# Routing three quarters of the tokens inside the attention stage, and the last chunk's shared-expert jobs behind the expert blocks

### Which function is being tuned?

```python
# E = 8 experts, M = 128, 2 of them per token; shared expert of 2 * 128
logits = (x @ wt.T + repeat(g @ wg.T)) / 2
scores = softmax(logits)
topk_w, topk_idx = top_k(scores, 2)
topk_w = topk_w / (topk_w.sum(-1, keepdims=True) + 1e-20)
gp = leaky(einsum('th,ehm->etm', x, w_gate)); up = einsum('th,ehm->etm', x, w_up)
y_all = einsum('etm,emh->eth', gp * up, w_down)
y = (y_all[topk_idx, arange(T)[:, None], :] * topk_w[..., None]).sum(1)
y = y + leaky(x @ sw_gate) * (x @ sw_up) @ sw_down       # the shared expert
s = y @ w_router                                         # one score per token
sel = top_k(s, 3/4 of the tokens of each batch)
out[sel] = gelu(y[sel] @ w_block); out[others] = y[others]
x = x + out
```

### What was edited?

The routing is split. The first 12 tiles in a new order (tiles 0 to 5 of either batch) are turned, given logits, experts and slots inside the steps of the attention stage, in one bank of the accumulator that is free there; the other four follow in the large stage, between the shared jobs. XS is no longer packed into blocks: each expert has a fixed region of 2176 rows, and tables say at which row a block starts. A first table of 17 blocks can be formed from the full blocks that the first 12 tiles give for certain; a second table has the other 22. SyncE reads each block's row from the table and loads from there; it waits for the 24 stores of the first part before block 0, and for the 8 stores of the second part before block 17. The padding is now 8 DMAs of 128 rows, one behind each expert's last row, instead of one over all of XS. TensorE does 6 of the 8 shared jobs ahead of the expert blocks; the two of the last chunk come behind the last block, and VectorE's part of them, with four score products, lies in the final part. Blocks are signalled in threes.

```diff
+TRIO = 3
+CAP = NTOK + P
+ROOM = 6 * (3 * P + 2) + 3 * D
+GROUPS = [[0, 1, 2, 3], [TB, TB + 1, TB + 2, TB + 3], [4, 5, TB + 4, TB + 5], [6, 7, TB + 6, TB + 7]]
+ORDER = [t for g in GROUPS for t in g]
+NA = 12
+NB1 = -(-(2 * NA * P - E * (P - 1)) // P)
+NB2 = NBK - NB1
...
-        XS = nc.dram_tensor("XS", (NBK * SLOTS, D + 1), F32, kind="Internal").ap()
+        XS = nc.dram_tensor("XS", (E * CAP, D + 1), F32, kind="Internal").ap()
...
+        def tensor_turn(pe, bk, g, k):
+            for i, t in enumerate(GROUPS[g]):
+                mm = pe.transpose(bk[:, i * P:(i + 1) * P], X1[:, t, k * P:(k + 1) * P], ident[:, :])
+            mm.then_inc(m_turn, 1)
+        def tensor_logits(pe, bk, part):
+            for k in range(KD):
+                for g in ((0, 1, 2), (3,))[part]:
+                    mm = pe.matmul(halves(bk[32 * g:32 * g + 32, :]), wt32[:, k, :], columns(g, k), start=k == 0, stop=k == KD - 1)
+            mm.then_inc(m_pe, 1)
+        def tensor_back(pe, bk, part):
+            rows = slice(0, (NA * 32 // 4, P)[part])
+            n = rows.stop
+            pe.wait_ge(m_act, SUMMED[part])
+            for t in range(4):
+                mm = pe.transpose(bk[:, t * n:(t + 1) * n], LT[rows, t * P:(t + 1) * P], ident[rows, rows])
+            mm.then_inc(m_pe, 1)
...
+        def tensor_total(pe, bk, part):
+            pe.wait_ge(m_route, MARKED[part])
+            pe.wait_ge(m_con, EARLIER)
+            pe.matmul(bk[0:NO[part] * E, 0:P], marks(part), ones[:, :], start=True, stop=True).then_inc(m_pe, 1)
+        def tensor_place(pe, bk, part):
+            n = NO[part] * E
+            pe.wait_ge(m_route, TOTALS[part])
+            pe.matmul(bk[:, 2 * P:2 * P + n], upper[:, :], marks(part), start=True, stop=False)
+            pe.matmul(bk[:, 2 * P:2 * P + n], TOT[0:n, :], earlier[0:n, 0:NO[part], :].rearrange("p t e -> p (t e)"),
+                      start=False, stop=True)
+            pe.matmul(bk[:, 3 * P:3 * P + E], TOT[0:n, :], same[0:n, :], start=True, stop=True).then_inc(m_pe, 1)
...
+        def scalar_columns(act, bk, g, k):
+            act.wait_ge(m_turn, 2 * g + k + 1)
+            act.copy(columns(g, k), halves(bk)).then_inc(m_copy, 1)
+        def scalar_logits(act, bk, part):
+            act.wait_ge(m_pe, LOGITS[part])
+            act.wait_ge(m_route, GUIDES)
+            rows = ROWS[part]
+            for h in range(2):
+                ins = act.activation(LT[rows, 2 * h * P:2 * (h + 1) * P], bk[rows, 2 * h * P:2 * (h + 1) * P], ACT.Identity,
+                                     bias=cgs[rows, h:h + 1])
+            ins.then_inc(m_act, 1)
+        def scalar_raise(act, part):
+            act.wait_ge(m_route, SHIFTED[part])
+            ts = slice(LO[part], LO[part] + NO[part])
+            act.activation(L[:, ts, :], L[:, ts, :], ACT.Exp, scale=0.5).then_inc(m_act, 1)
...
+        def vector_slots(dve, chain, bk, part):
+            n = NO[part]
+            ts = slice(LO[part], LO[part] + n)
+            dve.wait_ge(m_pe, PLACES[part])
+            chain(dve.tensor_tensor(SLB[:, ts, :], bk[:, 2 * P:2 * P + n * E].rearrange("p (t e) -> p t e", e=E),
+                                    per_expert(base[:, :], n), ALU.add), True)
+            for k in range(2):
+                chain(dve.tensor_tensor(EQ[:, ts, :], MM[:, k, ts, :], SLB[:, ts, :], ALU.mult), True)
+                chain(dve.tensor_reduce(SF[:, k, ts], EQ[:, ts, :], AX_X, ALU.add), True)
+            dve.tensor_copy(SI[:, :, ts], SF[:, :, ts]).then_inc(m_route, 1)
+            if part == 0:
+                chain(dve.tensor_copy(cA[:, :], bk[:, 3 * P:3 * P + E]), True)
+                chain(dve.tensor_tensor(base[:, :], base[:, :], cA[:, :], ALU.add), True)
+            else:
+                chain(dve.tensor_tensor(base[:, :], base[:, :], bk[:, 3 * P:3 * P + E], ALU.add), True)
+        def bounds(dve, chain, counts, m):
+            chain(dve.tensor_tensor(BEF[:, :, :], tri[0:1, :, :], counts.unsqueeze(1).broadcast_to([1, E, E]), ALU.mult), True)
+            chain(dve.tensor_reduce(bof[:, :], BEF[:, :, :], AX_X, ALU.add), True)
+            chain(dve.tensor_tensor(cum[:, :], bof[:, :], counts, ALU.add), True)
+            chain(dve.tensor_tensor(EBC[:, 0:m, :], cum[:, :].unsqueeze(1).broadcast_to([1, m, E]),
+                                    blk_f[:, 0:m].unsqueeze(2).broadcast_to([1, m, E]), ALU.is_le), True)
+            chain(dve.tensor_reduce(EBF[:, 0:m], EBC[:, 0:m, :], AX_X, ALU.add), True)
+        def vector_first_table(dve, chain):
+            m = NB1
+            dve.wait_ge(m_con, CONSTANTS)
+            chain(dve.tensor_scalar(cum[:, :], cA[0:1, :], -float(P - 1), None, ALU.add), True)
+            chain(dve.tensor_tensor(CMP[:, :, 0:NA], cum[:, :].unsqueeze(2).broadcast_to([1, E, NA]),
+                                    fill_f[:, 0:NA].unsqueeze(1).broadcast_to([1, E, NA]), ALU.is_gt), True)
+            chain(dve.tensor_reduce(full[:, :], CMP[:, :, 0:NA], AX_X, ALU.add), True)
+            bounds(dve, chain, full[:, :], m)
+            chain(dve.tensor_scalar(EBI[:, 0:m], EBF[:, 0:m], float(E - 1), None, ALU.min))
+            chain(dve.tensor_scalar(delta[:, :], full[:, :], -float(P), float(CAP), ALU.mult, ALU.add), True)
+            chain(dve.tensor_tensor(EBC[:, 0:m, :], EBC[:, 0:m, :], delta[:, :].unsqueeze(1).broadcast_to([1, m, E]), ALU.mult), True)
+            chain(dve.tensor_reduce(STF[:, 0:m], EBC[:, 0:m, :], AX_X, ALU.add), True)
+            chain(dve.scalar_tensor_tensor(out=STF[:, 0:m], in0=blk_f[:, 0:m], scalar=float(P), in1=STF[:, 0:m],
+                                           op0=ALU.mult, op1=ALU.add), True)
+            chain(dve.tensor_scalar(used1[:, :], bof[:, :], -1.0, float(NB1), ALU.mult, ALU.add), True)
+            chain(dve.scalar_tensor_tensor(out=used1[:, :], in0=used1[:, :], scalar=0.0, in1=full[:, :],
+                                           op0=ALU.max, op1=ALU.min), True)
+            dve.tensor_copy(STI[:, 0:m], STF[:, 0:m]).then_inc(m_route, 1)
...
+                        if s == 3:
+                            pe.wait_ge(m_route, GUIDES)
+                            pe.wait_ge(s_early, 1)
+                            tensor_turn(pe, psZ, 0, 0)
+                        if s == 4:
+                            pe.wait_ge(m_copy, 3)
+                            tensor_turn(pe, psZ, 1, 1)
+                        if s == 6:
+                            tensor_back(pe, psZ, 0)
...
+                        if s == 3:
+                            pe.wait_ge(m_copy, 1)
+                            tensor_turn(pe, psZ, 0, 1)
+                        if s == 4:
+                            pe.wait_ge(m_copy, 4)
+                            tensor_turn(pe, psZ, 2, 0)
+                        if s == 5:
+                            pe.wait_ge(m_copy, 6)
+                            tensor_logits(pe, psZ, 0)
...
+                        if s == 2:
+                            pe.wait_ge(z_dve, 4)
+                            pe.wait_ge(w_loaded, 16 * N_W)
+                            tensor_guides(pe, psZ)
+                        if s == 3:
+                            pe.wait_ge(m_copy, 2)
+                            pe.wait_ge(s_early, 2)
+                            tensor_turn(pe, psZ, 1, 0)
+                        if s == 4:
+                            pe.wait_ge(m_copy, 5)
+                            tensor_turn(pe, psZ, 2, 1)
+                        if s == 8:
+                            tensor_total(pe, psZ, 0)
+                        if s == 9:
+                            tensor_place(pe, psZ, 0)
...
-                            pool.tensor_tensor(X1[:, t, :], X[:, t, :], CB[:, b, :], ALU.add)
+                            ins = pool.tensor_tensor(X1[:, t, :], X[:, t, :], CB[:, b, :], ALU.add)
+                        ins.then_inc(s_early, 1)
...
+                        if s == 2:
+                            vector_guides(dve, psZ)
+                        if s == 6:
+                            vector_read(dve, chain_m, psZ, 0)
+                        if s == 7:
+                            vector_choose(dve, chain_m, 0)
+                        if s == 8:
+                            vector_total(dve, psZ, 0)
+                    vector_slots(dve, chain_m, psZ, 0)
+                    vector_first_table(dve, chain_m)
+                    vector_weights(dve, chain_m, 0)
...
+                CHUNKS = [0, 2, 1, 3]
+                JOBS = [(c, m) for c in CHUNKS for m in range(NS_)]
                 NJ = len(JOBS)
+                NF = NJ - NS_
...
+                    sp.wait_ge(m_route, TABLE[0])
+                    sp.wait_ge(s_g[0], 16 * NA // 2)
+                    sp.wait_ge(s_g[1], 16 * NA // 2)
+                    sp.wait_ge(s_g[2], 16 * NA)
                     for b in range(NBK):
+                        if b == RING:
+                            sp.wait_ge(m_route, TABLE[1])
+                            sp.wait_ge(s_pz, 2)
```

(208 more changed lines are left out.)

466 lines of the change are left out of this document (207 added, 259 removed).

### Where does the old version spend its time?

One profiled execution on the slowest core, in us unless ns is written; L12 is line 12 of the kernel. 1 busy time (PEld: TensorE's weight loads), 2 busy tenths in 40 slices (PEclk: granted clock), 3 DMA queues, 4 the chain that ended last, 5 costly groups with the idle time before them and its releaser, 6 DMA issues.

```text
span 388.8 us, 5791 instructions
## 1 busy us (share of the span) xinstructions
PE 304.7 (78%) x1625; PEld 210.1 (54%) x1625; DVE 212.7 (55%) x800; ACT 135.7 (35%) x428; POOL 149.8 (39%) x242
## 2 busy tenths in 40 slices
PE   0899999979998879768258299977999999137860
PEld 0366766556764645334153166546888888035750
DVE  4345554333621654567225755553776555079996
ACT  1166677552011543635021000002555555115420
POOL 1339989760030003162500377760566666300000
PEclk9999999999998775768759789996999999758995
DMA  5969930000069200000010032324556541290014
GB/s 157 252 154 311 284 98 3 0 3 0 2 204 270 56 0 0 0 2 1 15 37 1 27 108 97 108 95 124 146 159 163 159 150 64 72 370 2 1 51 166
DMA packets 36074, 38.02 MB, mean 98 GB/s; under 512 B 5182, under 2 KB 31679, under 8 KB 36034
## 3 DMA queue, kind: packets, MB, share of 16 engines
q1 hardware_dynamic: 31650, 29.04, 26.3%
q0 software_dynamic: 3408, 8.43, 6.2%
q10 hardware_dynamic: 976, 0.08, 0.2%
HBM read 21.88 MB, written 16.57 MB: 99 GB/s over the span
## 4 chain that ended last, share of the span: by engine, by line
PE 20%; DVE 10%; POOL 9%; issue 6%; DMA 5%; SPq 0%; ACT 0%; POOLq 0%; DVEq 0%
PE psU L2458 9%; POOL XS L2346 4%; PE psY L2476 4%; POOL XS L2354 4%; DMA XY<-YS 3%; PE psG L2448 2%; DVE GT L2750 2%; DVE X L2766 2%; DVE Y L2779 2%; DVE X L2771 2%; DVE GT L2746 1%; PE psY L2468 1%; PE psG L2382 1%; PE psU L2382 1%; POOL YS L2362 1%
## 5 line engine op out<-in xcount | busy, mean ns | idle before, releaser
L2362 POOL DMA_INDIRECT YS<-XY,IB x39 | 38.4, 984 | 36.4 <-DVE IB L2713 20.1
L2458 PE MATMUL psU<-WGU,XT 128*128 x156 | 42.2, 395 | 0.1
L2565 ACT COPY XT<-psG 128x256 f32<-128x256 f32 x39 | 14.7, 377 | 58.1 <-PE psG L2448 58.0
L1190 POOL TENSOR_SCALAR UU<-UU,rs 128x257 f32<-128x257 f32 x32 | 29.8, 933 | 0.0
L2458 PEld LDWEIGHTS psU<-WGU,XT 128*128 128x128 f32 x156 | 28.0, 200 | 2.8 <-issue 0.5
L1355 ACT ACTIVATE UU<-UU,nm 128x129 f32<-128x129 f32 x64 | 28.4, 452 | 0.7 <-DVE nm L1464 0.7
L1464 DVE CUSTOM_DVE_ANT_0 UU<-psS,BI 128x129 f32<-128x129 f32 x64 | 19.1, 356 | 17.4 <-PE psS L1243 17.4
L2346 POOL DMA_INDIRECT XS<-AI,SI x16 | 15.6, 975 | 29.9 <-DVE SI L2671 25.3
L1189 POOL TENSOR_SCALAR UU<-UU,rs 128x129 f32<-128x129 f32 x32 | 19.6, 613 | 16.7 <-DVE rs L1474 16.6
L867 POOL TENSOR_TENSOR AI<-X,CB 128x256 f32<-128x256 f32 x12 | 8.3, 719 | 39.7 <-DVE CB L1012 39.7
L2476 PE MATMUL psY<-WD,HT 128*128 x78 | 23.4, 384 | 0.0
(11 more groups left out here) (318 smaller groups left out, 704.0 us busy)
## 6 DMA issues: line engine op xcount, KB each, us to landing
XS<-PZ SPq DMA_DIRECT2D x1, 5011.5 KB, 21.2
XY<-XS SPq DMA_DIRECT2D x39, 128.5 KB, 2.3
YR<-YS SPq DMA_DIRECT2D x2, 1028.0 KB, 6.8
BI<-in_bias SPq DMA_DIRECT2D x4, 512.0 KB, 9.7
X<-in_x SPq DMA_DIRECT2D x2, 768.0 KB, 10.3
out_dram<-X SPq DMA_DIRECT2D x3, 512.0 KB, 3.0
WGU<-YS SPq DMA_DIRECT2D x1, 1028.0 KB, 10.3
XY<-YS SPq DMA_DIRECT2D x1, 1028.0 KB, 12.4
```

Source lines behind the costliest of these rows:

```text
L1190: pool.tensor_scalar(U[:, he, W1:WU], U[:, he, W1:WU], rs[:, d, 2 * he + 1:2 * he + 2], None, ALU.mult).then_inc(n_done, 1)
L2362: pool.indirect_dma_start(YS[:, :], bass.IndirectOffsetOnAxis(ap=IB[:, b, n:n + 1], axis=0), YB[i][:, n, :], None, bounds_check=2 * NTOK - ...
L2458: mm = pe.matmul(psU[b % 2][:, n * D:(n + 1) * D], XT[b % 2][:, k, n * P:(n + 1) * P], WGU[:, k, bass.ds(which[b], 1), :].rearrange("p a m ...
```

### How long did it take before?

| | |
|---|---|
| median of 3 runs | 386.41 us (382.86 to 387.89) |
| the profiled execution | 390.58 us, span 388.8 us |
| TensorE busy | 304.7 us (78%) |
| VectorE busy | 212.7 us (55%) |
| GpSimd busy | 149.8 us (39%) |
| ScalarE busy | 135.7 us (35%) |
| attention stage ends, routing stage begins | about 189.3 us |
| last store into XS lands | 262.1 us |
| first expert block on TensorE | 264.4 us |
| last expert blocks on TensorE | about 327 us |
| last part of YS read back | 350.4 us |

### Did it help?

Change in run time: +5.2%.

The changed kernel took 406.46 us (median of 10 runs, 404.32 to 409.31) against 388.09 us for the kernel before beside it (10 runs, 382.86 to 393.14): 1.0525 times the time before, 95% interval 1.0468 to 1.0582. It is slower by about 5%, not faster by 4%. Every ratio here leaves out the slow executions, those over 1.5% above the fastest of their kernel, so it isn't quite the quotient of the medians; the one trace of the kernel before is of such an execution (390.58 us, 2.5 us above the median). The profiled executions have spans of 403.2 us and 388.8 us, so the two traces differ by 14.4 us, less than the medians do.

What follows compares the result with a forecast made beforehand. The prediction took GpSimd's stores into XS to bound the kernel where the change acts; 33 - 10.5 - 4 - 2.5 = 16 us saved, from 386.4 to 370 us, with 361 to 379 us to hold 8 times in 10.

Steps and rivals of the forecast that it cites:

- What bounds the kernel before: Before the first expert block: GpSimd's 32 indirect stores into XS, 0.97 us each with 0.3 us between, 40 us in a row.
- The cost inside the attention stage: In the attention stage: turns, copies and logits pushed in lengthen it, 4.5 us for one wait and 6 us besides.
- TensorE's wait for GpSimd's sums: In the attention stage: TensorE must wait for GpSimd's 4.13 us of sums, estimated at 4.5 us.
- 6 us for the rest: In the attention stage: all pushed-in turns, copies and logits apart from TensorE's wait for GpSimd's sums, estimated at 6 us.
- The large stage: From that stage's start to block 0: about 42 us instead of 75, TensorE's path ending last, 33 us saved.
- VectorE's slots and first table: Before the large stage can begin: some 20 dependent VectorE steps add about 4 us.
- turns and stall together: On TensorE before block 0: its turns and a stall for the second table, counted within about 42 us.
- The moved jobs and the end: At the kernel's end: both moved jobs fit on free TensorE and GpSimd; VectorE's copying and four score products add about 2.5 us.
- The expert loop: In the 39 expert blocks: the loop should keep its pace.
- SyncE's reading of row numbers: In the expert loop: 2.5 us per block instead of 1.63 adds 34 us, ending at 404 us; slower had chance 0.03.

### Why was the prediction wrong?

The main cause of the slowdown is that the routing of 12 tiles, pushed between the steps of the attention stage, made the rest of that stage 25.9 us longer (63.5 us against 37.6 us from GpSimd's first sums of X1, the attention's result, to its last piece), while the large stage behind it (the rest of the routing, the stores into XS and the shared jobs) gave back only 12.8 us up to block 0, the first expert block. With all routing taken out of the attention stage and done in a stage of its own, the attention part was back at 39.0 us and the kernel took 407.5 us, about as long as the changed kernel's 406.5 us. In the order in which it was written, the interleaving hid next to nothing.

**What bounds the kernel before: right, for that kernel only.** The forecast said that 32 stores of 1.27 us each end last before the first expert block. In the kernel before they do: TensorE had waited 4.3 us for the loads that come after them. The change cut 8 stores from that chain, and then another chain was last.

**The cost inside the attention stage: the step that failed first.** The forecast put 10.5 us on the turns, copies and logits pushed in there, 4.5 for TensorE's wait for GpSimd's sums and 6 for the rest. It measured 25.9 us. The waits between 150 and 214 us of the changed kernel (engine and line, what it waited for, us in total, times, longest) show the chain:

```profile
ACT FT L344 <- PE psZ L303: 20.1, 6, 8.2
DVE PT L1385 <- PE psTt L1091: 14.8, 10, 5.2
...
DVE UU L1312 <- ACT RA L1167: 11.1, 3, 7.3
...
PE psZ L303 <- POOL AI L1250: 5.6, 1, 5.6
```

RA, made by ScalarE, is what VectorE needs for the next step's minimum, and that releases TensorE's next scores. Here are the longest of these waits in the changed kernel's timeline of all engines; GpSimd's second sums end at 173.65 us:

```profile
173.80 1.09 PE L303 MATMUL psZ<-ident,AI 128*128 128x128 f32 x4 [5.62 <-POOL AI L1250]
174.92 0.58 ACT L344 COPY FT<-psZ 128x512 f32<-128x512 f32 x1 [8.16 <-PE psZ L303]
175.41 1.09 ACT L1167 ACTIVATE RA<-psS 128x512 f32<-128x512 f32 x2
176.04 0.48 DVE L1312 CUSTOM_DVE_ANT_0 UU<-psS,RA,NL 128x256 f32<-128x256 f32 x1 [7.34 <-ACT RA L1167]
```

And this is a copy that stands ahead of the exponentials (UU) of its step, with TensorE and VectorE waiting behind them:

```profile
160.41 1.11 PE L303 MATMUL psZ<-ident,AI 128*128 128x128 f32 x4
161.56 0.58 ACT L344 COPY FT<-psZ 128x512 f32<-128x512 f32 x1 [3.65 <-PE psZ L303]
162.05 0.51 ACT L1193 ACTIVATE UU<-UU,nm 128x256 f32<-128x256 f32 x1
...
163.19 2.10 PE L1091 MATMUL psTt<-ident,UU 128*128 128x128 f32 x8 [1.66 <-ACT UU L1193]
...
164.34 0.69 DVE L1385 COPY PT<-psTt 128x512 f32<-128x512 f32 x1 [5.18 <-PE psTt L1091]
```

In these rows ScalarE works in the order of the program: stopped at the copy of turned columns (20.1 us over six copies), it doesn't give VectorE the next RA, nor TensorE the exponentials. In the kernel before, the same wait of VectorE for RA was 2.2 us and that for the transposed tiles 6.2 us (151 to 190 us). The Trainium skill says the same in "PSUM — Partial Sum Buffer", section "Engine vs sequencer instructions": the queues of ScalarE, VectorE and GpSimd are strict FIFO. The waits here agree with it. A term of "6 us for the rest" took the inserted work for busy time to be fitted into gaps; the gaps were the latency of a ring through three engines, and every round trip put into the ring lengthened it. Of the 25.9 us, three parts are told apart:

- TensorE's wait for GpSimd's second sums, 6.3 us: with these sums done first, the stretch fell from 63.5 to 57.3 us and the kernel from 406.5 to 399.0 us. The forecast had this wait and its place, at 4.5 us a little too low.
- Two copies standing ahead of the exponentials of their step, 11.4 us with the clock's share in it: put behind them as well, the stretch fell from 57.3 to 45.8 us and the kernel to 392.0 us. The forecast didn't name this wait; its 6 us for all the rest were to cover it.
- VectorE's choice of experts, 15 dependent steps ahead of the last attention step's own work: from the start of step 7 to the last piece of X1 it took 16.5 us against 9.9 in the kernel before, and 16.5 in both runs with another order. With all routing taken out it was 9.9 us again, so the 6.6 us belong to the inserted work; that most of them (4.6 us) are VectorE's choice is read from the trace, and no run moved it alone.

The remaining 1.6 us lie in steps 4 to 6 of the attention (21.9 us with both changes of order, 20.3 in the kernel before).

**The clock: not the cause of the first part, and mixed into the second.** From the first sums to the last piece of X1, TensorE was granted 0.66 of full speed after the change and 0.73 before, of its two levels 1.2 and 2.4 GHz; it was busy for 40.7 of these 63.5 us after and 28.0 of 37.6 before, the rest spent in waits. With the sums first the clock was 0.68 and 6.3 us of the stretch came back all the same; with all routing taken out it was 0.68 too, and the stretch was 39.0 us. With the copies moved as well it was 0.84, the same 212 matmuls kept TensorE busy for 31.9 us and not 40.0, and the stretch fell by 11.4 us where 7 were expected from the order alone. Eight transposes took 2.10 us at the lower level, and 1.04 at the higher in the run with the copies moved. Since the runs differ only in the order of instructions on other engines, the clock rose with the order; its share of the 11.4 us stays open. "TensorE: Matmul & The Clock Gate" of the Trainium skill, section "What's actually happening", gives 1.2 GHz for an idle or cold array and 2.4 for a busy one, which agrees with these rows in kind.

**The large stage: the step that failed second.** The forecast had block 0 come 42 us after the stage begins, and the stage begin 4 us after the attention ends: 46 us instead of 75 us, 29 us saved. Measured: 62.3 us instead of 75.1, 12.8 us saved. The forecast named the right chain, TensorE's jobs and not the stores, but priced it too low by 16.3 us. VectorE's slots and first table ran 5.9 us past GpSimd's last sum, not 4, and TensorE began 7.4 us after them, not 5; the other 12.0 us lie in what follows. From its first turn (226.92 us) to block 0 (275.90 us) it took 49.0 us, not 37: six jobs 31.0, turns 1.7, logits, turning back, totals and places 3.4, half clock in the first and last job 3.8, the wait for VectorE 6.3, and a copy of Y and two column products 2.3; the sum is 48.5. Most of the wait is the second table (where the last 22 blocks start, 4.7 us of VectorE): formed twice, it raised that wait from 6.32 to 11.27 us and put block 0 5.2 us later after the attention stage. The forecast had allowed 6 us for turns and stall together, where a row of some 20 VectorE steps of 0.2 us each could have been counted. One overlap of the kernel before was given up, which the forecast's count of six whole jobs held without saying so: there the wide products of the first two jobs ran while VectorE routed (from 208 us, 11.8 us ahead of the first store at 219.8), so they lay under the routing; after the change TensorE's first job comes 4.4 us behind the first store (228.6 against 224.2 us). The 24 stores of the first part had landed at about 258 us, but the jobs went on to 273.6.

**The moved jobs and the end: about right.** 2.5 us were forecast for VectorE's extra work at the end, and it measured 1.9 us (10.7 against 8.9 us from the first scores to the first comparison). The two jobs themselves fit in as forecast: from the last wide product of the blocks to the first scores took 12.1 us, and 12.2 before. With all eight jobs ahead of the blocks the kernel took 408.0 us, not to be told from 406.5. So this half of the change is neutral to slightly good, and the loss is that of the split routing.

**The expert loop: right.** It took 66.3 us against 65.5. SyncE's reading of row numbers, the way to a slower kernel that the forecast had named, cost nothing that shows; the kernel came out slower, but not by that way.

What stays open: the medians differ by 18.4 us and the two traces by 14.4 (the traced execution of the kernel before took 2.5 us more than its median, that of the changed kernel 1.4 us less), and the start of the stretch alone lies anywhere from 148.8 to 152.7 us in seven traces, so shares of one or two microseconds aren't certain. The order with the least loss still took 1.010 times the time before (1.006 to 1.015); moving VectorE's choice of experts off the attention ring, or the second table behind the jobs, wasn't tried.

### What carries over to other kernels?

Idle shares in a stage bound by a ring of waits (here, between 150 and 190 us of the kernel before, 26% of TensorE, 40% of VectorE and 61% of ScalarE) are no free room: an instruction pushed into an in-order queue delays everything behind it by its own wait, so price each inserted step by when its input is ready, and put it behind what the other engines are waiting for. When a change shortens the chain that ended last, work out the second one with every dependent VectorE step in it, and ask which work had been hidden under what is now removed. Before interleaving, measure the same work done apart: here both took 407 us, and only with the order put right did the interleaved kernel come to 392 us.

### What did the runs show of the hardware that was not expected?

- The order of two ScalarE copies moved the granted clock of TensorE over the same 212 matmuls from 0.68 to 0.84, and its busy time from 40.0 to 31.9 us.
- The way into the large stage cost 4.9 us before TensorE's first matmul in the kernel before (189.25 to 194.10 us), and three transposes later it stood for another 3.55 us with nothing in the profile to wait for; after the change it was 7.4 us (219.5 to 226.92 us), with GpSimd's first store 4.7 us in. It isn't what every change of stage costs: with the routing in a short stage of its own, TensorE's first matmul there came 0.4 us after the attention stage's last sum (187.77 to 188.13 us). What makes the difference isn't shown.
- SyncE's loads from rows read from a table kept up with the blocks about as well as loads from fixed ones: 66.3 against 65.5 us for 39 blocks.
